# A decoder layer on one core: another order of the first transfers and statistics, zero products ahead of the first matmuls, and some row work moved to ScalarE

## What was changed

- The constants come in two transfers: the identity right behind the first group of x, the rest behind the weights and biases. Waits follow this; the exponent -0.5 of the root is now set by GpSimd, not loaded.
- On TensorE two products of zeros (128x128 by 128x256) run before the weights are turned and two more after. The turn of the biases comes behind that of x.
- On VectorE x of group 0 is normalised ahead of the biases, and the statistics of groups 2 and 3 come behind the first two softmax steps.
- The normalising of the rows of pairs 2 and 3 goes from VectorE to ScalarE (VectorE computes the shift), and the root for pair 5 from GpSimd to a ScalarE square root and a VectorE reciprocal.
- The load of b1 counts on another semaphore.

```diff
         @block.sync
             sp.dma_start(xall[:, 0:G], x_rows[:, 0:G]).then_inc(x_first_in, 16)
-            sp.dma_start(cst[:], cst_in).then_inc(consts_in, 16)
+            sp.dma_start(cst[:, 0:P], cst_in[:, 0:P]).then_inc(ident_in, 16)
             sp.dma_start(w_in[:, 0], wq).then_inc(w_loaded, 16)
...
                 sp.dma_start(b_row[n:n + 1, 0], bias.rearrange("(o d) -> o d", o=1)).then_inc(b_loaded, 16)
+            sp.dma_start(cst[:, P:CONST_N], cst_in[:, P:CONST_N]).then_inc(consts_in, 16)
             sp.dma_start(xall[:, G:TILES], x_rows[:, G:TILES]).then_inc(x_rest_in, 16)
...
         @block.gpsimd
-                return nc.gpsimd.tensor_tensor(to, var, const("minus_half").to_broadcast([P, n]), ALU.pow)
+                return nc.gpsimd.tensor_tensor(to, var, minus_half[:].to_broadcast([P, n]), ALU.pow)
...
-                if there(p - 2):
+                if there(p - 2) and not last:
                     pool.wait_ge(z_var_ready, p - 1)
-                    to = z_rstd[:, pp] if p < PAIRS - 2 else z_late[:, pp]
+                    to = z_rstd[:, pp] if p < 4 else z_late[:, p - 4]
                     root(to, z_var[:, pp], 2).then_inc(z_rstd_ready, 1)
...
+            nc.gpsimd.memset(zeros[:], 0.0).then_inc(zero_row_set, 1)
             nc.gpsimd.memset(v_blk[:], 0.0).then_inc(zeros_set, 1)
-            nc.gpsimd.memset(zeros[:], 0.0).then_inc(zero_row_set, 1)
+            nc.gpsimd.memset(minus_half[:], -0.5).then_inc(zero_row_set, 1)
             ones(v_blk, HD, 1)
-            pool.wait_ge(consts_in, 16)
+            pool.wait_ge(zero_row_set, 2)
...
         @block.scalar
+            def z_normalise(p):
+
+                act.wait_ge(z_move_ready, p - 1)
+                for k in range(2):
+                    row = srow[:, 2 * p + k]
+                    nc.scalar.activation(row[:, 0:D], row[:, D:2 * D], ACT.Identity, bias=z_move[:, p - 2, k:k + 1],
+                                         scale=z_late[:, p - 2, k:k + 1]).then_inc(zn_ready, 1)
...
             def pair(g, pp, gates_of=None):
...
+                if p in (5, 6):
+                    z_normalise(p - 3)
...
             turned_rows(q)
+            act.wait_ge(z_var_ready, p)
+            nc.scalar.activation(z_root_one[:], z_var[:, 1], ACT.Sqrt).then_inc(z_root_ready, 1)
             act.wait_ge(z_var_ready, PAIRS)
             nc.scalar.activation(z_root[:], last_var[:], ACT.Sqrt).then_inc(z_root_ready, 1)
...
         @block.vector
+            normalise(0)
             dve.wait_ge(b_loaded, 32)
...
-            normalise(0)
             dve.wait_ge(b_turned, 1)
             V.tensor_copy(b_in[:].rearrange("p r n -> p (r n)"), pv[:, 0:4]).then_inc(b_ready, 1)
             dve.wait_ge(x_rest_in, 16)
             x_stats(1)
             x_var_of(1, 2)
-            x_stats(2)
-            x_stats(3)
-            x_var_of(2, GROUPS)
             dve.wait_ge(b_ready, 1)
+            dve.wait_ge(consts_in, 16)
             rope(0, 0)
...
             centre(0, 0)
             centre(1, 1)
+            x_stats(2)
+            x_stats(3)
+            x_var_of(2, GROUPS)
             attend(0, first=True)
...
+                if p in (5, 6):
+                    z_shift(p - 3, p - 2)
                 if there(p - 2):
                     group_norm(p - 2, pp)
-                if there(p - 3) and p < PAIRS - 1:
+                if there(p - 3) and p < 5:
                     z_normalise(p - 3, 1 - pp)
...
             V.tensor_scalar(last_var[:], last_mv[:, :, :, 1], LN_EPS, None, ALU.add).then_inc(z_var_ready, 2)
+            dve.wait_ge(z_root_ready, 1)
+            V.reciprocal(z_late[:, 3], z_root_one[:]).then_inc(z_rstd_ready, 1)
             z_shift(p - 1, p)
             route(2)
...
         @block.tensor
-                pe.wait_ge(consts_in, 16)
+                pe.wait_ge(ident_in, 16)
                 pe.wait_ge(w_loaded, 16 * 3)
...
+            def stir(n):
+
+                for _ in range(n):
+                    mm(turn_b[:, 0:2 * P], zeros[:, 0:P], zeros[:, 0:2 * P])
+
+            pe.wait_ge(zero_row_set, 2)
+            stir(2)
             turn_weights()
+            stir(2)
             turn_xn(0)
+            turn_biases()
             pe.wait_ge(w_ready, 7)
-            pe.wait_ge(b_ready, 1)
             project(0, 0, first=True)
```

More of the change, by code:

```diff
@@ L57 @@
           ("causal", S), ("pick", S), ("quarter", 4), ("slot", 4), ("xslot", 4), ("head_j", 4),
-          ("tile_half", 8), ("number", TILES), ("thr", TILES), ("nth", SLOTS), ("e_low", E), ("e_high", E), ("e_region", E), ("row", 1), ("minus_half", 1), ("backend_eps", 1)]
+          ("tile_half", 8), ("number", TILES), ("thr", TILES), ("nth", SLOTS), ("e_low", E), ("e_high", E), ("e_region", E), ("row", 1), ("backend_eps", 1)]
 CONST_AT, CONST_N = {}, 0
@@ L100, in constants @@
     put("e_region", REGION * np.arange(E))
-    put("minus_half", -0.5)
     put("backend_eps", BACKEND_EPS)
@@ L190, in build @@
         zeros = sb("zeros", [P, ROW])
+        minus_half = sb("minus_half", [P, 1])
         xall = sb("xall", [P, TILES, D])
@@ L265, in build @@
         z_rstd = sb("z_rstd", [P, 2, 2])
-        z_move = sb("z_move", [P, 4, 2])
-        z_late = sb("z_late", [P, 4, 2])
+        z_move = sb("z_move", [P, 6, 2])
+        z_late = sb("z_late", [P, 6, 2])
+        z_root_one = sb("z_root_one", [P, 2])
         logit = sb("logit", [P, G, E])
@@ L317, in build @@
         (x_first_in, x_rest_in, consts_in, w_loaded, b_loaded, g_loaded, bv_loaded, nw_loaded, r_loaded,
-         ctx_in_s, ctxv_in, expert_in, b1_loaded, b2_loaded, b1_turned, b1_ready, rows_out, rows_late, zeros_out, zero_row_set) = (sem(n) for n in (
+         ctx_in_s, ctxv_in, expert_in, ident_in, b2_loaded, b1_turned, b1_ready, rows_out, rows_late, zeros_out, zero_row_set) = (sem(n) for n in (
             "x_first_in", "x_rest_in", "consts_in", "w_loaded", "b_loaded", "g_loaded", "bv_loaded",
-            "nw_loaded", "r_loaded", "ctx_in_s", "ctxv_in", "expert_in", "b1_loaded", "b2_loaded", "b1_turned", "b1_ready", "rows_out", "rows_late", "zeros_out", "zero_row_set"))
+            "nw_loaded", "r_loaded", "ctx_in_s", "ctxv_in", "expert_in", "ident_in", "b2_loaded", "b1_turned", "b1_ready", "rows_out", "rows_late", "zeros_out", "zero_row_set"))
         (w_turned, w_ready, b_rotated, b_turned, b_ready, g_turned, g_ready, zeros_set, ones_set, bf_ready,
@@ L383, in _ @@
             sp.dma_start(nw_all[:], norm_w.partition_broadcast(P)).then_inc(nw_loaded, 16)
-            sp.dma_start(b1_rows[:], b1.rearrange("e (c p) -> (e c) p", p=P)).then_inc(b1_loaded, 16)
+            sp.dma_start(b1_rows[:], b1.rearrange("e (c p) -> (e c) p", p=P)).then_inc(r_loaded, 16)
             for h in range(2):
@@ L396, in clear @@
                              zeros[:].unsqueeze(1).to_broadcast([P, REGION // P, ROW])).then_inc(zeros_out, 16)
-            sp.wait_ge(zero_row_set, 1)
+            sp.wait_ge(zero_row_set, 2)
             clear(0)
@@ L568, in _ @@
             rope_sum(0, 1)
+            pool.wait_ge(consts_in, 16)
             pool.wait_ge(q_part_ready, 1)
@@ L768, in _ @@
                 copy(to[:, 1], src[:, 0]).then_inc(w_ready, 1)
-            act.wait_ge(consts_in, 16)
             xn_copy(0)
@@ L774, in _ @@
                 copy(g_t[:].rearrange("p a (n c h) -> p a n c h", n=2, c=2)[:, :, :, twice], src).then_inc(g_ready, 1)
+            act.wait_ge(consts_in, 16)
             softmax(0, 0)
@@ L849, in turned_rows @@
                 copy(zn_t[:, pp], last_zt_b if p == PAIRS - 1 else zt_b[:, 256 * pp:256 * pp + 256]).then_inc(zn_t_ready, 1)
[L851 to L857, removed]
             heads(q, 1)
@@ L1198, in z_shift @@
                 dve.wait_ge(z_rstd_ready, b)
-                a, n = a - 4, b - a
+                a, n = a - 2, b - a
                 mean = (z_mv if n == 1 else last_mv)[:, a % 2:a % 2 + n, :, 0]
@@ L1209, in route @@
                     dve.wait_ge(z_rstd_ready, 2 * g + 2)
-                    rstd = z_late[:, 2 * g - 4:2 * g - 2].rearrange("p a t -> p (a t)")
+                    rstd = z_late[:, 2 * g - 2:2 * g].rearrange("p a t -> p (a t)")
                     k = vl.add(V.tensor_tensor(logit[:], raw, rstd.unsqueeze(2).to_broadcast([P, G, E]), ALU.mult))
@@ L1308, in _ @@
             y_stats(GROUPS - 1, 1)
-            dve.wait_ge(r_loaded, 32)
+            dve.wait_ge(r_loaded, 48)
             dve.wait_ge(rw_summed, 1)
@@ L1344, in _ @@
             V.tensor_scalar(last_var[:], last_mv[:, :, :, 1], LN_EPS, None, ALU.add).then_inc(z_var_ready, 2)
+            dve.wait_ge(z_root_ready, 1)
+            V.reciprocal(z_late[:, 3], z_root_one[:]).then_inc(z_rstd_ready, 1)
             z_shift(p - 1, p)
             route(2)
-            dve.wait_ge(z_root_ready, 1)
-            V.reciprocal(z_late[:, 2:4], z_root[:]).then_inc(z_rstd_ready, 2)
+            dve.wait_ge(z_root_ready, 2)
+            V.reciprocal(z_late[:, 4:6], z_root[:]).then_inc(z_rstd_ready, 2)
```

(6 more changed lines are left out.)

## The computation

```python
x = x + attn(layernorm(x))          # 16 heads of 8, rope on q and k, plain softmax
x = x + xattn(layernorm(x), ctx)    # mLSTM-like: 8 heads of 16; gates from [q, k, v];
                                    # decay exp(log_D - max) times qk, normalised, then a norm of each head
x = x + ffn(layernorm(x))           # top-1 of 8 experts: gelu(x @ W1[e] + b1[e]) @ W2[e] + b2[e]
# layernorm: (x - mean) / sqrt(var + 1e-5)
```

## Baseline

| | |
|---|---|
| median of 3 runs | 254.62 us (254.56 to 256.9) |
| the profiled execution: its own time, its span | 255.75 us, 253.9 us |
| PE busy | 215.9 us (85%) |
| DVE busy | 181.1 us (71%) |
| POOL busy | 152.1 us (60%) |
| ACT busy | 134.0 us (53%) |
| chain that ended last | PE 49%, DVE 25%, issue 11%, DMA 5%, ACT 4%, POOL 3% |

### One profiled run, no edit

One profiled execution on the slowest core, in us unless ns is written; L12 is line 12 of the kernel. 1 busy time (PEld: TensorE's weight loads), 2 busy tenths in 40 slices (PEclk: granted clock), 3 DMA queues, 4 the chain that ended last, 5 costly groups with the idle time before them and its releaser, 6 DMA issues.

```text
span 253.9 us, 6510 instructions
## 1 busy us (share of the span) xinstructions
PE 215.9 (85%) x1999; PEld 175.3 (69%) x1999; DVE 181.1 (71%) x537; ACT 134.0 (53%) x310; POOL 152.1 (60%) x163
## 2 busy tenths in 40 slices
PE   0876879899999999996999898967549599999991
PEld 0435558767887788785778687756444399999980
DVE  2768999989899898969665897998988433333320
ACT  2202375954445444864475756324362288888850
POOL 3248959325942695257324679847777347777763
PEclk9999999999999999999799999999658999999997
DMA  6699999979926993799200000003122633333100
GB/s 196 157 178 338 295 269 221 199 198 230 222 69 174 232 224 78 211 222 227 47 3 3 1 4 0 0 0 128 62 86 105 145 107 96 92 104 93 46 17 0
DMA packets 33712, 32.23 MB, mean 127 GB/s; under 512 B 6479, under 2 KB 30598, under 8 KB 33684
## 3 DMA queue, kind: packets, MB, share of 16 engines
q1 hardware_dynamic: 32180, 28.73, 48.8%
q0 software_dynamic: 1504, 3.16, 3.6%
HBM read 11.88 MB, written 20.46 MB: 127 GB/s over the span
## 4 chain that ended last, share of the span: by engine, by line
PE 49%; DVE 25%; issue 11%; DMA 5%; ACT 4%; POOL 3%; SPq 1%; POOLq 1%; ACTq 0%; DVEq 0%
PE bank L1442 42%; PE bank L1502 3%; DVE smax L1005 3%; DMA xall<-in_x 2%; DVE prob L1009 2%; DVE d_lhs L1259 2%; DMA sorted_rows<-srow,dest 2%; PE bank L1798 2%; DVE srow L954 1%; DVE srow L1193 1%; DMA yn_t_all<-sorted_rows 1%; POOL rot L443 1%; PE bank L1537 1%; ACT d_rhs L647 1%; DVE xn L972 1%
## 5 line engine op out<-in xcount | busy, mean ns | idle before, releaser
L1442 PE MATMUL bank<-k_slot,q_part 128*128 128x256 f32 x128 | 34.6, 394 | 3.4 <-DVE k_slot L1131 2.7
L656 ACT ACTIVATE prob<-prob 128x512 f32<-128x512 f32 x32 | 20.2, 630 | 32.2 <-DVE prob L1009 31.9
L630 POOL DMA_INDIRECT out<-v_blk,tile_token x23 | 22.8, 990 | 16.0 <-issue 11.2
L1427 DVE TENSOR_TENSOR v_blk<-bank,yn_t_all 128x128 f32<-128x128 f32 x23 | 6.7, 292 | 31.8 <-PE bank L1442 31.8
L882 ACT ACTIVATE prob<-bank,b_t 128x128 f32<-128x128 f32 x92 | 26.1, 365 | 6.3 <-PE bank L1442 6.2
L1005 DVE TENSOR_REDUCE smax<-bank 128x8 f32<-128x512 f32 x32 | 24.8, 774 | 2.6 <-PE bank L1442 2.5
L1442 PEld LDWEIGHTS bank<-k_slot,q_part 128*128 128x128 f32 x128 | 21.8, 189 | 6.4 <-issue 4.2
L1442 PEld LDWEIGHTS bank<-v_blk,prob_t 128*64 128x64 f32 x512 | 21.7, 137 | 6.2 <-issue 4.4
L1442 PE MATMUL bank<-w_sb,prob 128*128 x184 | 25.0, 279 | 1.1 <-ACT prob L882 1.1
L647 ACT ACTIVATE prob_t<-bank 128x512 f32<-128x512 f32 x32 | 17.5, 594 | 12.8 <-PE bank L1502 12.7
L1442 PE MATMUL bank<-v_blk,prob_t 128*64 128x18 f32 x512 | 23.3, 213 | 1.0 <-ACT prob_t L647 1.0
(11 more groups left out here) (213 smaller groups left out, 511.7 us busy)
## 6 DMA issues: line engine op xcount, KB each, us to landing
sorted_rows<-zeros SPq DMA_DIRECT2D x8, 2056.0 KB, 20.5
yn_t_all<-sorted_rows SPq DMA_DIRECT2D x23, 128.5 KB, 2.1
w_sb<-in_L_ffn_W SPq DMA_DIRECT2D x1, 2048.0 KB, 10.1
ctx_tok<-in_ctx SPq DMA_DIRECT2D x4, 256.0 KB, 3.0
ctx_v<-in_ctx SPq DMA_DIRECT2D x2, 512.0 KB, 8.8
xall<-in_x SPq DMA_DIRECT2D x1, 768.0 KB, 5.4
cst<-constants SPq DMA_DIRECT2D x1, 581.0 KB, 4.4
ctx_t_all<-in_L_ffn_b SPq DMA_DIRECT2D x1, 512.0 KB
```

What stands on the lines that cost most here:

```text
L630: pool.indirect_dma_start(out_rows, bass.IndirectOffsetOnAxis(ap=tile_token[:, s:s + 1], axis=0), f_out[:, s, :], None, bounds_check=TOK - ...
L656: nc.scalar.activation(prob[:, i % 4], prob[:, i % 4], ACT.Exp, scale=HD ** -0.5).then_inc(exped, 1)
L1442: mm = lambda o, a, b, start=True, stop=True: T.matmul(o, a, b, start=start, stop=stop, skip_group_check=True)
```

## On the chip

New time over old: 0.9883, so faster.

The changed kernel took 253.53 us (median of 15 runs), the kernel before beside it 256.39 us; the ratio is 0.9883, with a 95% interval from 0.9853 to 0.9912. That is 1.2% faster, about 3.0 us. The profiled execution took 252.95 us, its span is 251.1 us, 2.8 us less than before.

The account below looks back on a forecast made before the run. Until the scores one chain (transfers, weights turned, projections, rope, masks) was taken to set the time, then VectorE in the first softmax steps. Terms -2.9 + 2.6 - 0.8 - 1.3 = -2.4 us gave 252.2 us, range 249.5 to 254.8.

Parts of the forecast that it names:

- a term that was set to zero: Root of pair 5 moved off GpSimd: frees GpSimd but adds a reciprocal on VectorE, counted as zero.
- one that was counted at 1.3 us: Cross stage: normalising passes of pairs 2 and 3 leave VectorE, for which TensorE waits; 1.3 of 1.7 us gained.
- projections about 1 us earlier: Start: with only the identity ahead of the weights, the first projections begin about 1 us earlier.
- scores 2.9 us earlier: End of the start chain: earlier projections and their earlier fast rate bring the first scores some 2.9 us forward.
- 2.6 us of statistics paid in full: Statistics of groups 2 and 3, moved behind the first two softmax steps where VectorE sets the pace, cost 2.6 us.
- a relief of 0.8 us: Cast held up by GpSimd's vx_blk fill, or the normalising ahead caught instead: 1 to 2 us possible, 0.8 counted.
- the cast: The cast that GpSimd's vx_blk fill held up for 3.72 us; it may wait 1 to 2 us less.
- the way to the other side: Later rate not early, statistics paid in full, TensorE slow again after first scores: 256.5 us; slower by over 1%: 0.07.
- the prediction had 1.1: Lead left from the start's terms: scores 2.9 us earlier, 2.6 us of statistics paid back, 0.8 us relief.
- 1.9 us for the earlier fast rate: Eight first projection records, zero products ahead: 1.4 us if the later rate comes halfway, 2.9 if before; 1.9 counted.

## Afterwards

### Why the prediction came out near the right time by a sum that was partly wrong

The forecast was 252.2 us, 2.4 us below the 254.62 us that the kernel before was then known to take. Measured were 253.53 us and a ratio of 0.9883, about 3.0 us (the median of the kernel before was 256.39 us this time). The direction and about the size held, by luck: a term that was set to zero was the largest, and one that was counted at 1.3 us was almost nothing.

**The main cause, and the step that failed.** The change moves the root of the variances of one pair of row tiles (pair 5) from GpSimd to ScalarE and VectorE. The prediction said that this frees GpSimd but adds a reciprocal on VectorE: zero. With that root alone moved, all else as before, the kernel took 0.9909 of the time before (0.9873 to 0.9944), some 2.3 us of 258. The prediction counted the reciprocal, which does cost 0.14 us on VectorE's chain, and not what GpSimd does next: it issues the scatters of the sorted rows, and the first fetch of rows for the experts waits for twelve of them. Without the root and its wait, three scatters go out 1.2 to 1.3 us earlier against the rest, and the four behind them, which wait for ScalarE's rows, follow after a pause of 3.1 instead of 1.7 us.

The fetch began 3.2 to 4.1 us behind the issue of the twelfth scatter in the eight traces with the root moved, and 4.1, 5.5 and 6.1 us in the three with the root on GpSimd. Where it came late, TensorE idled for 2.2 and 3.4 us behind its dummy products, its granted clock fell to 0.50, and the first expert matmuls took about 2 us instead of 1.1. From ScalarE's first copy of expert weights to the first gelu it was 9.7 us on average (three traces, 7.6 to 11.3) against 7.2 (eight traces, 6.7 to 7.9); the difference is about the gain of the root alone, though single traces of the two sides overlap.

That the pause lets earlier scatters drain can be counted in the traces, where each scatter reports 16 landings. When the ninth was issued, 48 landings were still to come, its own included, in all three traces with the root on GpSimd, and 32 to 44 in the eight with it moved. The twelfth then landed 3.9, 5.3 and 5.9 us after its issue in the three, and 3.0 to 3.9 us in the eight. No run changed the pause alone, so that the backlog makes the scatters late fits these counts, but is not shown by itself. The Trainium skill's page "DMA: Bandwidth & Descriptors", section "Anatomy of one DMA — SWDGE (gpsimd) path", gives about 2.0 us plus the bytes at 436 GB/s for each transfer; for 128 rows of 1,028 bytes that makes an estimate of 2.3 us. The traces do not agree: the scatters took 2.9 us at their shortest, and up to 5.9 us where they followed each other without the longer pause.

**Rows of pairs 2 and 3 on ScalarE: mis-sized.** The prediction took 1.3 us for two passes of 1.07 us that leave VectorE. Pair 2's is worth nothing: VectorE, without the pass, waits 0.75 us for GpSimd's residual rows, and from the statistics of pair 2 to those of pair 3 it is 5.87 or 5.88 us in all eleven traces, with and without. Pair 3's is worth 0.33 us, and about 0.1 us goes again behind it, ahead of the last variance.

**The start: near the sum forecast, with one term too small and one missing.** The prediction had projections about 1 us earlier, scores 2.9 us earlier, 2.6 us of statistics paid in full, and a relief of 0.8 us. In the profile it was 0.87 us; 3.23 us; 2.65 us (22.03 to 24.68); and 2.0 us. Most of that relief was not in the cast, where the prediction put it, which took 3.18 us instead of 3.72, but in the normalising ahead of it, which beside a waiting GpSimd took 1.11 us instead of 2.60. What the sum left out is the fallen clock. The prediction named it as the way to the other side, behind the first scores and with an end at 256.5 us that it did not add up from terms; the clock fell ahead of the first scores: after 2.86 us of idle time it was 0.50, and 1.3 us went between the first score and the statistics (5.12 us, against 3.79 us in the run in which more zero products kept TensorE busy). In sum 1.37 us was left at the first rope of group 1, where the prediction had 1.1. With the start alone changed the kernel took 0.9971 of the time (0.9942 to 1.0), about 0.75 us, which is not clear of nothing.

**What the zero products bring depends on the execution.** With them the eight projection records took 3.67 us in all three traces that have the whole change at the start, but 5.37 and 5.76 us in two that have a small edit behind the zero products (the statistics put back, more products ahead of the scores); without them it was 5.82 to 6.63 in six traces of four kernels. The prediction's 1.9 us for the earlier fast rate stands between these.

**The cast.** The Trainium skill's page "SBUF — State Buffer", section "SBUF: two separate sides", says that GpSimd and a VectorE instruction that needs a second port, as in a two-port mode, hold a shared pair of ports in turn, for a whole instruction. The trace fits that, though it does not show the mode of the cast: the cast of 128x16 elements, 3.18 us long, ends at 31.0 us, where the second of GpSimd's two fills behind each other (3.72 and 0.95 us) ends.

So the forecast was met by luck: some 1 us too much was counted for VectorE's rows and 2.3 us too little for GpSimd's root, and the start was worth 0.75 us where 1.1 was counted.

### What to carry to other kernels

When an instruction leaves an engine, read what stands next in that engine's stream, above all if it issues transfers: a root of 0.7 us on GpSimd, which the chain that ended last did not pass through, was worth 0.9%, with the scatters standing behind it. Taking a pass from an engine gives nothing where the engine then waits for another one, as VectorE did for GpSimd here; look for the wait that ends last there. And one trace of a kernel can be one of its better executions: here two traces of the same kernel differed by 2.7 us in the stretch that decided.

### What the runs showed of the hardware

TensorE's granted clock fell to 0.50 in or just behind idle times of 2.15 and 3.37 us ahead of the first expert matmuls, and of 2.86 to 2.87 us ahead of the first scores in four traces. It did not fall there behind 2.66 to 2.67 us in five traces, of which one, without zero products, had it fall 8.6 us after the first score. Once it did not fall behind 2.87 us either, and fell about as much later. The kernel before met both, 2.67 us without a fall and 2.87 us with one. Kept busy ahead of the first scores, TensorE ran slow some 8 us later as well. So what zero products bring differs from trace to trace, by up to 2.1 us in the first projections alone (3.67 to 5.76 us).

The granted clock reads 1.00 from the start, although the first projections of the kernel before needed 0.83 us a record and those in the loop 0.47. The first level that a trace lists, 1.00, stands at 5.9 to 9.4 us in the three traces in which these projections took 3.67 us, at 12.5 and 13.9 us in the two with 5.37 and 5.76 us, and at 13.3 to 16.0 us in the six without zero products. Ahead of that entry the 1.00 of the column is no reading.
